# A post-norm attention block with quantised FFN: out_w and the residual rows loaded earlier, the second FFN matmul two tiles behind the first, norm and quantisation passes moved from VectorE to ScalarE and Pool

**Profiler page.** One profiled execution on the slowest core, in us unless ns is written; L12 is line 12 of the kernel. 1 busy time (PEld: TensorE's weight loads), 2 busy tenths in 40 slices (PEclk: granted clock), 3 DMA queues, 4 the chain that ended last, 5 costly groups with the idle time before them and its releaser, 6 DMA issues.

```text
span 1522.4 us, 30327 instructions; the slowest of 8 cores (1509.4 to 1522.4 us)
## 1 busy us (share of the span) xinstructions
PE 1287.0 (85%) x9988; PEld 639.3 (42%) x9988; DVE 960.0 (63%) x1653; ACT 786.3 (52%) x1058; POOL 127.2 (8%) x127
## 2 busy tenths in 40 slices
PE   4899999899999998989478847599888889889896
PEld 1444444444444444545233423244444444344443
DVE  1332266567565566757234545788888888888874
ACT  0245667677587777969435603344443444444441
POOL 3000000000000000000123320000000101010100
PEclk9999999999999999999588978799999999999998
DMA  9912046557244353524841260000000000000000
GB/s 142 160 34 43 15 126 213 154 189 236 69 127 118 120 153 95 184 59 158 225 143 56 71 152 14 1 14 15 15 15 15 14 15 15 29 14 15 14 15 28
DMA packets 45936, 125.27 MB, mean 82 GB/s; under 512 B 4704, under 2 KB 21088, under 8 KB 44128
## 3 DMA queue, kind: packets, MB, share of 16 engines
q1 hardware_dynamic: 34272, 101.84, 20.7%
q0 software_dynamic: 11376, 19.40, 8.4%
q10 hardware_dynamic: 144, 2.10, 0.5%
HBM read 125.94 MB, written 16.78 MB: 94 GB/s over the span
## 4 chain that ended last, share of the span: by engine, by line
PE 53%; DVE 16%; ACT 11%; issue 9%; DMA 7%; POOL 2%; DVEq 1%; ACTq 0%; POOLq 0%; SPq 0%
PE psA L600 14%; ACT ptb L640 9%; PE pf L452 8%; PE pf L462 8%; PE psS L504 7%; PE psS L583 6%; PE psA L523 6%; DVE hp L863 4%; DMA wo_s<-wo 3%; DMA xr<-xq 2%; DVE q L910 2%; PE pf L487 2%; PE pf L565 1%; DMA wv_s<-wv 1%; DVE ptb L806 1%
## 5 line engine op out<-in xcount | busy, mean ns | idle before, releaser
L640 ACT ACTIVATE ptb<-psS 128x1024 bf16<-128x1024 f32 (+7 forms) x640 | 547.4, 875 | 287.3 <-PE psS L504 271.4
L523 PEld LDWEIGHTS psA<-vv,ptb 128*128 128x128 bf16 x4352 | 216.1, 99 | 201.6 <-issue 100.8
L600 PE MATMUL psA<-w2s,q2T 128*128 128x512 fp8e4 x1024 | 257.5, 397 | 44.1 <-ACT q2T L652 44.1
L523 PE MATMUL psA<-vv,ptb 128*128 128x65 bf16 x4352 | 244.7, 196 | 51.4 <-DVE ptb L806 44.7
L452 PE MATMUL pf<-xT,wkq_s 128*128 128x512 bf16 x768 | 240.6, 394 | 25.4 <-DMA xT<-xt 18.1
L583 PE MATMUL psS<-w1s,q1T 128*128 128x512 fp8e4 x1024 | 232.2, 386 | 15.7 <-ACT q1T L652 15.7
L504 PE MATMUL psS<-qT,kT 64*128 64x512 bf16 (+7 forms) x1280 | 231.7, 357 | 15.7 <-ACT ptb L640 12.0
L667 ACT ACTIVATE gt<-hp 128x1024 bf16<-128x1024 f32 x64 | 67.6, 1057 | 187.1 <-DVE hp L863 187.1
L600 PEld LDWEIGHTS psA<-w2s,q2T 128*128 128x128 bf16 x1024 | 97.9, 101 | 152.3 <-issue 68.2
L583 PEld LDWEIGHTS psS<-w1s,q1T 128*128 128x128 bf16 x1024 | 99.9, 99 | 136.4 <-issue 26.4
L462 PE MATMUL pf<-wv_s,xT 128*128 128x512 bf16 x512 | 141.7, 396 | 6.4 <-DVE vv L746 3.6
(11 more groups left out here) (83 smaller groups left out, 975.1 us busy)
## 6 DMA issues: line engine op xcount, KB each, us to landing
stage<-w1t SPq DMA_DIRECT2D x64, 512.0 KB, 4.8
stage<-w2t SPq DMA_DIRECT2D x64, 512.0 KB, 4.7
xT<-xt POOLq DMA_DIRECT2D x8, 1024.0 KB, 41.0
wspill<-tern SPq DMA_DIRECT2D x64, 128.0 KB, 2.0
xr<-xq SPq DMA_DIRECT2D x16, 512.0 KB, 3.8
out<-xr SPq DMA_DIRECT2D x16, 512.0 KB, 2.6
wkq_s<-wkq POOLq DMA_DIRECT2D x8, 512.0 KB, 5.7
w1s<-wspill SPq DMA_DIRECT2D x4, 1024.0 KB, 16.0
```

What stands on the lines that cost most here:

```text
L523: i = e.matmul(psA[:, h * 512 + c * 65:h * 512 + (c + 1) * 65], ptb[:, po:po + 128], vv[:, vo + 65 * h:vo + 65 * (h + 1)], start=(kb == 0 ...
L600: r = e.matmul(psA[:, nn * 512:(nn + 1) * 512], q2T[:, cc * 128:(cc + 1) * 128], w2s[:, cc * E + nn * 512:cc * E + (nn + 1) * 512], start= ...
L640: e.activation(bass.AP(ptb, (g % 3) * 1024 + noff(g), [[3 * 1024, 128], [512, 2], [1, w]]), bass.AP(psS[g % 2], noff(g), [[1024, 128], [51 ...
```

**Starting point.**

| | us |
|---|---|
| median of 3 runs (lowest to highest) | 1524.76 (1524.56 to 1526.6) |
| profiled execution: time, span of the slowest core | 1523.99, 1522.4 |
| spans of the eight cores | 1509.4 to 1522.4 |
| busy: TensorE, VectorE, ScalarE, Pool | 1287.0, 960.0, 786.3, 127.2 |

**Reference program.**

```python
qkv = einsum('bse,ehd->bshd', x, qkv_w) + qkv_b
q, k, v = split(qkv, 3, axis=-1)
probs = softmax(where(tril, q @ k.T / sqrt(64), large_negative))
x = _layernorm(x + einsum('bqhd,hde->bqe', probs @ v, out_w) + out_b)
h = layernorm(x, ln1_w, ln1_b)
h = bitlinear(h, w1, b1)          # rows rounded to 8 bits by their largest value, weights to -1, 0, 1
h = gelu(h, approximate=False)
h = layernorm(h, ln2_w, ln2_b)
h = bitlinear(h, w2, b2)
x = _layernorm(x + h)
```

**Patch.** The output weights come in three loads (four chunks during pair 4 to 5, two after the projections of pair 6, two after those of pair 7) instead of one. The residual rows of the first three tiles are loaded, and get the output bias, before the last pair. Both FFN weight loads are issued together, from ScalarE's queue. VectorE takes the statistics of the first norm right after each tile of x1; the norm's three passes over the tile are Pool's, as is the last pass of the last norm. ScalarE applies the second norm and quantises. The gelu output has three buffers, `af` and `q1` two, and `f1` runs two tiles ahead of `f2`. The buffers lie elsewhere. The spill buffer is declared BF16 at half the length, with the same bytes. The background weight work avoids a few more steps.

```diff
+            and not is_diag(g) and STEPS[g][:2] != (6, 3)]
     for i in range(NW):
         BG[free[i * len(free) // NW]] = base + i
 
 
...
+
+N_T1 = [0, 2, 4] + [6 + 10 * t + 8 for t in range(NTIL - 3)]
+N_T2 = [6 + 8 * t + 2 * min(t, NTIL - 3) for t in range(NTIL)]
+
+
+
+
...
     q1T = at("q1T", [128, 2 * E], BF16, rQ + 4096)
-    gt = [at(f"gt{i}", [128, HID], BF16, rT + 8192 * i) for i in range(2)]
...
-    q2 = [at(f"q2{i}", [128, HID], F16, rT + 8192 * i) for i in range(2)]
+    gt = [at(f"gt{i}", [128, HID], BF16, o) for i, o in enumerate((rT, rT + 8192, rW + 4096))]
+    q2 = [at(f"q2{i}", [128, HID], F16, o) for i, o in enumerate((rT, rT + 8192, rW + 4096))]
     q2T = at("q2T", [128, HID], BF16, rT + 16384)
     x1b = at("x1b", [128, E], F32, rT + 24576)
     sqt = at("sqt", [128, E], BF16, rT + 28672)
     ln1w = at("ln1w_s", [128, E], BF16, rP)
...
+    q1 = [at(f"q1{i}", [128, E], F16, o) for i, o in enumerate((rP + 4096, rW + 12288))]
+    x1k = at("x1k", [128, 4 * E], BF16, rK)
+    x1q = at("x1q", [128, 2 * E], BF16, rQ)
+    x1s = at("x1s", [128, 9 * E], BF16, rG + 12288)
...
-
-            e.wait_ge(sem["fl_pe"], AT["Q", 7, 3] + 1)
-            for k in range(4):
-                e.wait_ge(sem[f"d_sp{k}"], 16 * 16)
             e.dma_start(obr[:, :], bass.AP(outb_d, 0, [[0, 128], [1, E]])).then_inc(sem["d_ob"], 16)
-            for k in range(4):
-                e.dma_start(w1s[:, k * 8192:(k + 1) * 8192], wsp_d[0, :, k * 8192:(k + 1) * 8192]).then_inc(sem["d_w1"], 16)
...
-            e.wait_ge(sem["s_pe"], 7 * 80)
             for t in range(3):
                 residual(t)
-            for k in range(4):
-                e.dma_start(w2s[:, k * 8192:(k + 1) * 8192], wsp_d[1, :, k * 8192:(k + 1) * 8192]).then_inc(sem["d_w2"], 16)
             for t in range(3, NTIL):
                 e.wait_ge(sem["x1_dve"], t - 2)
...
+            def wo_load(first, n):
+                e.dma_start(bass.AP(wo, wo_off(first), [[NP * E, 128], [E, n], [1, E]]),
+                            bass.AP(wo_d, first * 128 * E, [[E, 128], [128 * E, n], [1, E]])).then_inc(sem["d_wo"], 16)
+
             for p in range(2, NP):
                 e.wait_ge(sem["fl_pe"], AT["Q", p - 2, 3] + 1)
                 wkq_load(p)
-
-            e.wait_ge(sem["fl_pe"], AT["Q", 7, 3] + 1)
-            e.dma_start(bass.AP(wo, 0, [[NP * E, 128], [E, NP], [1, E]]),
-                        bass.AP(wo_d, 0, [[E, 128], [128 * E, NP], [1, E]])).then_inc(sem["d_wo"], 16)
+                if p == 6:
+                    e.wait_ge(sem["fl_pe"], AT["V", 1, 31] + 1)
+                    wo_load(0, 4)
+            e.wait_ge(sem["fl_pe"], AT["Q", 6, 3] + 1)
+            wo_load(4, 2)
...
+
+            e.wait_ge(sem["fl_pe"], AT["Q", 7, 3] + 1)
+            wo_load(6, 2)
...
                 power()
-                if t == 13:
-                    power()
+                power(col(FM + 2 * t + 1))
...
+            def front(t):
+
+                a = af[t % 2]
+                if t == 0:
+                    e.wait_ge(sem["d_l1"], 32)
+                elif t == 1:
+                    e.wait_ge(sem["fl_pe"], NTILES)
+                else:
+                    e.wait_ge(sem["t_pe"], N_T1[t - 2] + 2)
+
+                e.wait_ge(sem["rs_pool"], 2 * (t + 1))
+                mine(e.tensor_scalar(a[:, :], x1_ap(t), col(FM + 2 * t), col(FM + 2 * t + 1), ALU.add, ALU.mult))
+                mine(e.tensor_tensor(a[:, :], a[:, :], ln1w[:, :], ALU.mult))
+                e.tensor_tensor(a[:, :], a[:, :], ln1b[:, :], ALU.add).then_inc(sem["fr_pool"], 1)
...
             def with_b2(t):
                 if t == 0:
                     e.wait_ge(sem["d_b2"], 16)
-                    e.wait_ge(sem["x1_dve"], NTIL)
-                    e.wait_ge(sem["fl_pe"], NTILES)
                 else:
                     e.wait_ge(sem["fo_dve"], t)
                 e.tensor_tensor(x1b[:, :], x1_ap(t), b2r[:, :], ALU.add).then_inc(sem["x2_pool"], 1)
...
+            def final(t):
+
+                k = n_rs
+                power()
+                e.wait_ge(sem["rs_pool"], k + 1)
+                e.tensor_scalar(xr[t % 3][:, :], xr[t % 3][:, :], col(MV + 2 * (k % 4)), col(RS + k % 8), ALU.add,
+                                ALU.mult).then_inc(sem["ob_pool"], 1)
+
+            e.wait_ge(sem["x1_dve"], NTIL)
+            for t in range(3):
+                front(t)
             power()
             with_b2(0)
+            power()
+            front(3)
+
             for t in range(NTIL):
                 if t > 0:
-                    power()
+                    final(t - 1)
                 if t + 2 < NTIL:
                     power()
+                if t + 4 < NTIL:
+                    front(t + 4)
                 if t + 1 < NTIL:
-                    power()
                     with_b2(t + 1)
-            power()
+            final(NTIL - 1)
...
-                e.wait_ge(sem["te_act"], N_T2[t] + (k if k < 7 or t + 2 >= NTIL else 7) + 1)
+                e.wait_ge(sem["te_act"], N_T2[t] + k + 1)
...
-            for t in range(2):
+            for t in range(3):
                 t1(t, 0)
                 t1(t, 1)
-                if t == 0:
+                if t < 2:
                     for i in range(4):
-                        f1(0, i)
+                        f1(t, i)
             for t in range(NTIL):
-                if t + 1 < NTIL:
+                if t + 2 < NTIL:
                     for i in range(3):
-                        f1(t + 1, i)
+                        f1(t + 2, i)
                 t2(t, 0)
                 t2(t, 1)
-                if t + 1 < NTIL:
-                    f1(t + 1, 3)
+                if t + 2 < NTIL:
+                    f1(t + 2, 3)
                 for k in range(8):
                     f2(t, k)
                     if k < 6:
                         t2(t, k + 2)
-                    elif t + 2 < NTIL:
-                        t1(t + 2, k - 6)
+                    elif t + 3 < NTIL:
+                        t1(t + 3, k - 6)
...
+                if g == 7 * 80 + 2:
+
+                    e.wait_ge(sem["fl_pe"], AT["Q", 7, 3] + 1)
+                    for k in range(4):
+                        e.wait_ge(sem[f"d_sp{k}"], 16 * 16)
+                    for r, ws, d in ((0, w1s, "d_w1"), (1, w2s, "d_w2")):
+                        for k in range(4):
+                            e.dma_start(ws[:, k * 8192:(k + 1) * 8192].bitcast(BF16),
+                                        wsp_d[r, :, k * 4096:(k + 1) * 4096]).then_inc(sem[d], 16)
...
+            def norm(t, i):
+
+                if i == 0:
+                    e.wait_ge(sem["nb_dve"], t + 1)
+                    e.wait_ge(sem["sq_act"], 4 * t + 4)
+                seg = gt[t % 3][:, i * 1024:(i + 1) * 1024]
+                e.activation(seg, seg, AF.Identity, bias=col(NB + t % 2), scale=col(RS + N_POW[t] % 8)).then_inc(sem["no_act"], 1)
+
+            def quantise(t, i):
+
+                if i == 0:
+                    e.wait_ge(sem["s2_dve"], t + 1)
+                e.activation(q2[t % 3][:, i * 1024:(i + 1) * 1024], gt[t % 3][:, i * 1024:(i + 1) * 1024], AF.Identity,
+                             bias=MAGIC, scale=col(QS + t % 3)).then_inc(sem["q2_act"], 1)
+
+            t1(0, 0)
+            t1(0, 1)
+            for i in range(4):
+                gelu(0, i)
+            t1(1, 0)
+            t1(1, 1)
+            for i in range(4):
+                gelu(1, i)
+                norm(0, i)
+            t1(2, 0)
+            t1(2, 1)
             for t in range(NTIL):
-                if t + 1 < NTIL:
-                    for i in range(3):
-                        gelu(t + 1, i)
-                t2(t, 0)
-                t2(t, 1)
-                if t + 1 < NTIL:
-                    gelu(t + 1, 3)
+                for i in range(4):
+                    if i == 3:
+                        t2(t, 0)
+                        t2(t, 1)
+                    if t + 2 < NTIL:
+                        gelu(t + 2, i)
+                    if t == 0 and i < 2:
+                        norm(1, 2 * i)
+                        norm(1, 2 * i + 1)
+                        quantise(0, 2 * i)
+                        quantise(0, 2 * i + 1)
+                    elif t > 0 and i < 2:
+                        quantise(t, 2 * i)
+                        quantise(t, 2 * i + 1)
                 for k in range(8):
                     if k < 6:
                         t2(t, k + 2)
-                    elif t + 2 < NTIL:
-                        t1(t + 2, k - 6)
+                    elif t + 3 < NTIL:
+                        t1(t + 3, k - 6)
+                    if t + 2 < NTIL and k % 2 == 1:
+                        norm(t + 2, k // 2)
...
+                e.wait_ge(sem["x1_dve"], t + 1)
+                spread((x1_ap(t, 0, 512), x1_ap(t, 512, E)), [], col(FM + 2 * t, 2))
...
-            def front(t, kept):
-
-                b = 2 * (t % 2)
```

(185 more changed lines are left out.)

35 lines of the change are left out of this document (14 added, 21 removed).

**Forecast.** The prediction took steady FFN to carry most of the time, with ScalarE's chain allowing no gain there. Its terms, 1524.8 - 16 (output weights) - 6 (FFN start) + 16 (steady FFN) - 14 (ends), gave about 1505 us, range 1468 to 1527.

**Outcome.** Run time went up by 3.9%.

The changed kernel takes 1585.82 us (median) against 1525.28 us: 3.9% slower, ratio 1.039, 95% interval 1.0375 to 1.0405.

What follows compares the result with a forecast made beforehand.

Steps and rivals of the forecast that it cites:

- the gain at the output weights: Last head pair: most of TensorE's 20.9 us wait for output weights goes, some given back to concurrent FFN weight loads; -16 us.
- the price of the first norm on Pool: FFN start: the norm begins on Pool after the last row tile, three passes before the first FFN matmul; +5 us.
- the gain of the two-tile lead: FFN start: first matmuls of two more tiles fill TensorE's 18.3 us quantisation wait; only partly used, -6 us net with Pool's norm.
- the size of the loss per tile: Steady FFN: ScalarE's quantise passes lengthen its chain; 35 to 37 us a tile, about +1.2 us over 13 tiles, +16 us.
- overlap of the first tiles, less the last two: FFN ends: earlier overlap gives back about a period's wait, last two tiles expose 4.2 us quantisation each; -14 us together.
- The contention that it feared: Last head pair: both FFN weight loads running at once give back some of the output weights' gain, within the -16 us.
- The strongest case on the other side: ScalarE's chain makes the FFN tile 37.5 us, +35 us instead of +16; output weights' gain lost to contention: about 1533 us.
- low case: Steady FFN: the waits per tile vanish instead, and the kernel takes near 1465 us.
- The rival explanation, Pool slowing VectorE: Follow-up's rival, steady FFN: Pool slows VectorE passes (2.42, not 0.69 us); norm on VectorE keeps tile at 37 us or more.

**Why the prediction was wrong.**

The forecast was 1505 us with a range up to 1527 us; the kernel took 1585.8 us. It was on the wrong side. Four steps of its sum failed: the gain at the output weights (-16 us forecast, 0.5 us kept), the price of the first norm on Pool (5 us forecast, 16.4 us measured), the gain of the two-tile lead, and the size of the loss per tile. A fifth loss, 9.4 us by the background weight work, stood in no term. Measured, as means of the eight cores, up to the last output of the second matmul:

| stretch | forecast, us | measured, us |
|---|---|---|
| attention up to pair 7 of the heads | 0 | +9.4 |
| pair 7: output weights loaded earlier | -16 | -0.5 |
| start of the FFN: -11 for the lead of two tiles, +5 for the first norm on Pool | -6 | +16.4 for the first norm |
| steady FFN, 13 tiles | +16 | about +31 |
| overlap of the first tiles, less the last two | -14 | about 0, the lead's 11 us above included |
| sum | -20 | +56.8 |

**Main cause.** ScalarE runs its instructions in program order, and the change put four quantise passes, 1.13 us each, two behind each of the first two gelus of a tile. Those gelus lead to the eviction that releases the second matmul. TensorE's wait there grew to 4.1 us, and a tile took 37.6 us against 35.2 us. The FFN took 30.9 us more: over half of the 56.8 us by which the last output of the second matmul came later. With the same passes put ahead of the first gelu, where ScalarE idled 6.5 us, and nothing else changed, the kernel took 1541.1 us instead of 1585.8, and the FFN 575.6 us instead of 621.6.

**The steady FFN: mechanism right, a term mis-sized.** The prediction saw the quantise passes in that chain and the last norm segment behind the tile's last eviction, and gave 35 to 37 us a tile over a base of 34.8 us, which it had from a count of sums; the tiles stood 35.2 us apart. It charged 1.2 us over 13 tiles, +16 us, where 2.4 us were measured (37.6 less 35.2), about +31 us. What the sum lacked is the slow clock at TensorE's restart, worth about 1.6 us of a tile; without it the tile would be about 36.0 us, an estimate (37.6 less 1.6), and the prediction's own middle figure. The quantise pass was also a little longer than assumed (1.13 us, not 1.06).

The clock shows so. After the wait of 4.1 us the granted clock was at 0.50, 1.2 GHz, and the first eight matmuls took 2.92 us instead of 1.73; the low level was there at the restart in 69 of 69 steady tiles. With the quantise passes ahead of the gelus the wait was 2.2 us, and the low level was there in 15 of 77 tiles. Those took 35.5 us, the other 62 took 33.9 us: 1.6 us for the clock alone, at the same wait. The Trainium skill ("TensorE: Matmul & The Clock Gate", section "What's actually happening") has idleness bring the array back to 1.2 GHz; the traces of both orders agree in so far as the longer idle time met the low level every time and the shorter one seldom. The kernel before had it in 34 of 73 tiles, but its tiles stood about 35.2 us apart with it and without. So there it cost nothing that shows. VectorE was busy for 171.7 of 200 us in that stretch; that its work set the pace there is likely, but wasn't tried.

**The first norm: a failed step.** The prediction charged 5 us for moving it to Pool and set a larger gain against it. It cost 16.4 us: the norm's three passes (1.19, 2.12 and 2.12 us) and VectorE's reduction and quantisation, which before ran under the last output tiles, now began after the last x1 tile, and TensorE waited 20.1 us for them. With tile 0's norm alone put back ahead of the last x1 tiles, the kernel took 1573.7 us. The FFN's length didn't change by it.

**The lead of two tiles: a gain that was paid back.** The prediction gave 14 us for the overlap of the first tiles and 11 us for filling TensorE's wait of 18.3 us at the start of the FFN. That wait went, but others of up to 9.0 and 6.9 us came there. Counted from the first FFN matmul, the first sum of the fifth tile came 13.7 us earlier than before (136.2 against 149.9 us); at the end, from the last tile's first sum to the last output, it took 71.6 us instead of 52.8. So the two ends together gave nothing back, and the FFN became longer by what 13 tiles of 2.4 us give. With the quantise passes in the better order the FFN took 575.6 us, 15 us under the kernel before: the lead and the relief of VectorE are worth something only once ScalarE isn't in the way. How those 15 us divide between them wasn't tried.

**The output weights: the step furthest off.** The 20.9 us wait was gone, as forecast, and the 16th exp of the last pair came 16.7 us earlier. By the pair's last exp, 0.5 us of it was left, so the -16 us came to nothing: the lead was given back within the pair. VectorE's new statistics of each x1 tile, about 1.9 us each, came between the output tiles of the pair. Taken after the pair instead, with Pool's short pass for each, they left the pair at 131.4 us rather than 146 us. The prediction counted these statistics nowhere. The contention that it feared (both FFN weight loads at once) isn't needed to explain it: the loads stayed where they were in that run.

**The background weight work: overlooked.** The diff also keeps it off the three steps before each diagonal block and off the last block of queries of pair 6, and that cost 9.4 us before the last pair. With the old placement the last exp of pair 6 was back at 725.1 us, though the last pair gave 7 us of it back. Which of the two exclusions did it wasn't tried.

**The strongest case on the other side** was a tile of 37.5 us with the output weights' gain lost. Both came true. The prediction priced it at 1533 us; by its own terms (1524.8 - 6 + 35 - 14) it is 1540 us, and the rest up to the measured time is the first norm, the lead and the weight work. Its low case, 1465 us if the waits of the tiles vanish, isn't worked out; 13 waits of 2.5 us taken off its other terms make 1456 us.

**The rival explanation, Pool slowing VectorE,** is real, but by the trace it isn't what made the changed kernel's tile longer. With the norm's pass back on VectorE, three VectorE passes beside Pool's took 1.23, 2.43 and 2.42 us instead of 0.54, 0.69 and 0.69 us, and the kernel took 1588.1 us. Those 4.2 us are more than the 2.5 to 3.3 us that the move was expected to bring. In the changed kernel one pass of a tile is slowed and an idle gap behind it takes it up. The Trainium skill ("SBUF — State Buffer", section "Who interferes with whom") says that a VectorE instruction with two SBUF inputs contends with a GpSimd one that reads SBUF, and that one in a two-port mode does too. The passes with two inputs agree (2.43 against 0.69 us); whether the pass with one input, also slowed, was in such a mode no run shows.

**What to carry to other kernels.**

Work moved to a less busy engine costs by its place in that engine's program order, not by its busy share: ScalarE had 38.8 us of idle time in 200 us and was still the last link, and the same passes a few instructions earlier were worth 44.7 us. When a wait is taken away, look for what the change adds to the engine that stands next in line; here 1.9 us of statistics per tile ate a removed wait of 21 us. What is done "as soon as the data is there" on one engine may have been hidden under another's work before: see what stood beside it, above all at the seam between two stages. And look in the trace of before whether a stage already has the slow clock: its price isn't fixed. Here it cost nothing that shows in the tiles of 35.2 us and 1.6 us in those of 33.9.

**What was not expected of the hardware.**

- A TensorE wait of 4.1 us in each tile went with a granted clock of 0.50 soon after the restart in 69 of 69 tiles, one of 2.2 us in 15 of 77. The stretch behind the restart took 17.5 us in a tile of the first kind and 15.9 us where the clock stayed at 1.00, so cutting the wait by 1.9 us brought 1.6 us more on top.
- VectorE's passes with two inputs of 1024 bf16 elements beside Pool's took 3.5 times as long (2.43 against 0.69 us), and those of one input 1.23 instead of 0.54 us; Pool's own pass grew only from 2.12 to 2.38 us.
- Eight DMA issues on ScalarE, the FFN weight loads, held its exps up: 4.90 us of idle time before the next exp, and TensorE waited 4.53 us for it.
